# Cross-attention and its output projection as one stage of a decoder layer

**Trace summary.** One profiled execution on the slowest core, in us unless ns is written; L12 is line 12 of the kernel. 1 busy time (PEld: TensorE's weight loads), 2 busy tenths in 40 slices (PEclk: granted clock), 3 DMA queues, 4 the chain that ended last, 5 costly groups with the idle time before them and its releaser, 6 DMA issues. The chain is left out here.

```text
span 2784.2 us, 43682 instructions
## 1 busy us (share of the span) xinstructions
PE 2426.0 (87%) x14828; PEld 1803.4 (65%) x14828; DVE 1524.8 (55%) x3692; ACT 1104.5 (40%) x2958; POOL 758.5 (27%) x862
## 2 busy tenths in 40 slices
PE   7978877874999999889999588888978775999998
PEld 6857665764888888768888366666647653444444
DVE  6646653433565566453322487877866444555554
ACT  2112233333565555531111587877862111222221
POOL 2432330000343343200000366656640001222221
PEclk9989988996999999989999798988988887999999
DMA  5447769986344444263332565555624667111110
GB/s 200 174 180 237 221 183 266 262 235 196 126 152 164 135 152 149 85 220 112 107 107 91 115 125 103 101 98 98 121 57 157 159 173 249 38 38 38 44 51 31
DMA packets 217682, 386.27 MB, mean 139 GB/s; under 512 B 103488, under 2 KB 153152, under 8 KB 208736
## 3 DMA queue, kind: packets, MB, share of 16 engines
q1 hardware_dynamic: 202288, 352.68, 45.2%
q0 software_dynamic: 3808, 14.68, 1.8%
q10 hardware_dynamic: 11456, 17.33, 1.8%
HBM read 257.10 MB, written 127.55 MB: 138 GB/s over the span
## 5 line engine op out<-in xcount | busy, mean ns | idle before, releaser
L1550 PE MATMUL x_turned_p<-x_ident,x_scaled 112*125 112x112 f32 x1536 | 289.1, 302 | 37.1 <-POOL x_scaled L1472 36.6
L1453 ACT ACTIVATE x_prob<-x_biased,x_least 112x375 f32<-112x375 f32 x512 | 304.8, 599 | 16.4 <-DVE x_least L1507 14.4
L1550 PEld LDWEIGHTS x_turned_p<-x_ident,x_scaled 112*125 112x125 f32 x1536 | 261.7, 213 | 69.3 <-POOL x_scaled L1472 48.4
L1537 PE MATMUL x_score<-x_k,x_q 96*112 96x376 f32 x512 | 231.3, 455 | 54.9 <-DVE x_least L1507 27.9
L1507 DVE CUSTOM_DVE_ANT_0 x_biased<-x_score,x_hide 112x375 f32<-112x375 f32 x512 | 269.9, 545 | 0.3 <-issue 0.3
L1787 POOL TENSOR_TENSOR f_h<-f_gated,f_upped 128x512 f32<-128x512 f32 x84 | 98.9, 1178 | 587.0 <-ACT f_gated L1769 585.7
L768 ACT ACTIVATE s_prob<-s_biased,s_least 112x112 f32<-112x112 f32 x512 | 193.0, 379 | 154.2 <-DVE s_least L875 152.1
L833 POOL TENSOR_TENSOR s_scaled<-s_prob,s_inverse 112x448 f32<-112x448 f32 x128 | 136.3, 1065 | 315.1 <-PE s_turned_p L958 255.8
L1472 POOL TENSOR_SCALAR x_scaled<-x_prob,x_inverse 112x375 f32<-112x375 f32 x384 | 220.9, 592 | 0.0
L1537 PEld LDWEIGHTS x_score<-x_k,x_q 96*112 96x112 f32 x512 | 101.6, 199 | 136.4 <-issue 90.0
L1437 DVE COPY x_probT<-x_turned_p 125x336 f32<-125x336 f32 x256 | 129.4, 506 | 69.9 <-PE x_turned_p L1550 66.6
(11 more groups left out here) (215 smaller groups left out, 6136.7 us busy)
## 6 DMA issues: line engine op xcount, KB each, us to landing
s_ctx<-in_ctxT SPq DMA_DIRECT2D x16, 1504.0 KB, 6.5
x_q<-cross_q SPq DMA_DIRECT2D x48, 448.0 KB, 10.9
x_k<-cross_kT SPq DMA_DIRECT2D x48, 376.0 KB, 5.4
x_parts<-q_x_parts SPq DMA_DIRECT2D x14, 1024.0 KB, 5.5
k_x_parts<-x_parts SPq DMA_DIRECT2D x14, 1024.0 KB, 13.4
k_inner_raw<-in_w_inner SPq DMA_DIRECT2D x14, 1024.0 KB, 8.5
v_x_parts<-x_parts SPq DMA_DIRECT2D x14, 1024.0 KB, 11.8
cross_q<-c_qT_parts POOLq DMA_DIRECT2D x14, 1024.0 KB, 6.0
```

Source lines behind the costliest of these rows:

```text
L1453: act.activation(prob[u.i][:, j, :], biased[u.i][:, j, :], ACT.Exp, bias=least[u.i][:, j:j + 1], scale=-1.0, accum_out=total[u.i][:, j:j + ...
L1537: pe.matmul(score[j][0:S, 0:S2P], q_in[at.i][:, QUADS * g + j, :], k_in[at.i][:, g // 4 * QUADS + j, :], start=True, stop=True).then_inc(s ...
L1550: ins = pe.transpose(turned_p[h.i][0:SC, c, 0:S], scaled[u.i][:, j, c * SC:(c + 1) * SC], ident[0:S, 0:S])
```

**Timings so far.**

- time, median of 3 (us): 2780.09 (2775.03 to 2803.08)
- the profiled execution (us): 2786.03, span 2784.2
- TensorE busy: 2426.0 us, 87%
- VectorE, ScalarE, GpSimd busy: 55%, 40%, 27%
- mean granted TensorE clock: 0.929
- DMA: 386.27 MB, mean 139 GB/s

**Computes.**

```python
x = x + xattn(layernorm(x), ctx, ctx)      # 32 heads of 32, 8 key/value groups
x = x + ffn(layernorm(x))

# xattn
scores = einsum('bghnd,bgsd->bghns', query, key) / 32 ** 0.5
scores = where(mask, scores, finfo.min)
out = einsum('bghns,bgsd->bghnd', softmax(scores), value)
return out @ w_out.T
# ffn
fake_quant(t): s = max(abs(t)) / 127 per row; clip(round(t / s), -128, 127) * s
gate, up = qlinear(x, w_gate), qlinear(x, w_up)
return qlinear(silu(gate) * up, w_down)
```

**Change tried.** One function replaces the cross-attention stage and the second use of the output stage. It walks through one list of slots, a head in each, on all engines, with the loops written out. Heads' probabilities lie in four groups of buffers and are scaled in place; waits go by head. The attention of 16 heads is taken out of the accumulator as high part and rest, straight into tiles of 128 tokens. When a tile's last batch is done, its projection is spread over 28 slots, one block of three products at a time. Norm and quantisation work on one tile while heads go on: the centred row is quantised, and the reciprocal root of all tiles is taken once at the end. The feed-forward stage finds its row scales on chip, loads five of six weight chunks and the column scales itself, and its loops too are written out.

```diff
+def fused_cross_block(nc, sem, q, k2T, v2, mask, woT, x, x_out, xqT, x_scale, ahead, consts):
+    RING = 4
+    LEAD = 2
+    TURN_LAG = 8
+    COPY_LAG = 9
+    MIX_AT = [(3, 5, 6), (2, 3, 4)]
+    ready = [-(-(t + 1) * P // S) - 1 for t in range(TILES)]
+    begin = [H * (ready[t] + 1) + 19 for t in range(TILES)]
+    TURN_X = 48
+    SLOTS = range(begin[-1] + 56)
...
         # ScalarE
+            for s in SLOTS:
+                h = s - COPY_LAG
+                if 0 <= h < HEADS and h % 2 == 0:
+                    copy_probT(act, copy, h, act_copied)
+                if s < HEADS:
+                    exp(s)
+                n = (s - 31) // HALF_HEADS
+                if (s - 31) % HALF_HEADS == 0 and 0 <= n < HALVES:
+                    take_high(n)
+                t = tile_at(s, 40)
+                if t is not None:
+                    act.wait_ge(step_inverse, t + 1)
+                    act.activation(centred[:, :], centred[:, :], ACT.Identity, bias=round_up[:, 0:1], scale=most[:, 1:2]).then_inc(rounded, 1)
...
         # GpSimd
+            for u in range(SLOTS[-1] // QUADS + 1):
+                if u < HEADS // QUADS:
+                    pool.wait_ge(inverted, u + 1)
...
         # VectorE
+            def add_bias(h):
+                dve.wait_ge(scored, h + 1)
+                if h >= RING * QUADS:
+                    dve.wait_ge(turnp_done, h - RING * QUADS + 1)
...
+            for s in SLOTS:
+                if s < HEADS:
+                    add_bias(s)
+                if s % QUADS == 0 and 1 <= s // QUADS <= HEADS // QUADS:
+                    invert(s // QUADS - 1)
+                h = s - COPY_LAG
+                if 0 <= h < HEADS and h % 2 == 1:
+                    copy_probT(dve, dve.tensor_copy, h, dve_copied)
+                n = (s - 33) // HALF_HEADS
+                if (s - 33) % HALF_HEADS == 0 and 0 <= n < HALVES:
+                    take_rest(n)
+                for half in range(2):
+                    t = tile_at(s, 13 + 16 * half)
+                    if t is not None:
+                        add(t, half)
...
         # TensorE
+            def turn_p(h):
+                u, j = divmod(h, QUADS)
+                pe.wait_ge(scale_done, h + 1)
+                bank = bank_free(("head", h))
+                for c in range(CH):
+                    ins = pe.transpose(turned_p[bank][0:SC, c, 0:S], prob[u % RING][:, j, c * SC:(c + 1) * SC], ident[0:S, 0:S])
+                ins.then_inc(turnp_done, 1)
...
+            for s in SLOTS:
+                if s + LEAD < HEADS:
+                    scores(s + LEAD)
+                if 0 <= s - TURN_LAG < HEADS:
+                    turn_p(s - TURN_LAG)
+                for Q in range(HEADS // QUARTER):
+                    for c in range(CH):
+                        if s == QUARTER * Q + 16 + MIX_AT[Q % 2][c]:
+                            mix(Q, c)
+                for half in range(2):
+                    for k in range(KC):
+                        t = tile_at(s, 16 * half + 3 * k // 2)
+                        if t is not None:
+                            project(t, half, k)
...
-EARLY = 3
+EARLY = 1
...
     # feed-forward stage, loads
+            for c in range(CHUNKS):
+                if c >= EARLY:
+                    sp.dma_start(*inner_load(late, (c - EARLY) * CHUNK_ROWS, gate_up, c, sizes[c])).then_inc(inner_in[c], 16)
+                load_scale(gate_scale, chunk(c), c * CHUNK_ROWS, sizes[c] * P, scale_in[c])
+                load_scale(up_scale, chunk(c), ROWS + c * CHUNK_ROWS, sizes[c] * P, scale_in[c])
...
-        cross_attention_block(nc, sem, cross_q, k2T, v2, mask, cross_attT, consts)
...
-            output_block(nc, sem, "e", cross_attT, x_woT, x1, x2, consts, xqT=xqT, x_scale=x_scale, ahead=loads)
+            fused_cross_block(nc, sem, cross_q, k2T, v2, mask, x_woT, x1, x2, xqT, x_scale, loads, consts)
```

More of the change, by code:

```diff
@@ L1323, in _, with tile_at, parts_of @@
                 turn_q(At(TILES // 2 - 1, 1))
-def cross_attention_block(nc, sem, q, k2T, v2, mask, attT, consts):
+def fused_cross_block(nc, sem, q, k2T, v2, mask, woT, x, x_out, xqT, x_scale, ahead, consts):
+    HEADS = B * H
+    RING = 4
+    LEAD = 2
+    TURN_LAG = 8
+    COPY_LAG = 9
+    QUARTER = 2 * QUADS
+    HALF_HEADS = H // 2
+    HALVES = 2 * B
+    ATT = 3
+    MIX_AT = [(3, 5, 6), (2, 3, 4)]
+    TINY = QMIN_SCALE * EPS ** 0.5
+    ready = [-(-(t + 1) * P // S) - 1 for t in range(TILES)]
+    begin = [H * (ready[t] + 1) + 19 for t in range(TILES)]
+    TURN_X = 48
+    SLOTS = range(begin[-1] + 56)
+    def tile_at(s, offset):
+        return begin.index(s - offset) if s - offset in begin else None
+    def parts_of(n):
+        token = n // 2 * S
+        first = min(S, P - token % P)
+        parts = [(token // P, token % P, 0, first)]
+        if first < S:
+            parts.append((token // P + 1, 0, first, S - first))
+        return parts
+    parts_until = list(itertools.accumulate(len(parts_of(n)) for n in range(HALVES)))
+    turns = []
+    for s in SLOTS:
+        if 0 <= s - TURN_LAG < HEADS:
+            turns.append(("head", s - TURN_LAG))
+        if tile_at(s, TURN_X) is not None:
+            turns.append(("tile", tile_at(s, TURN_X)))
+    turn_index = {turn: i for i, turn in enumerate(turns)}
     with ExitStack() as ctx:
@@ L1365, in cross_attention_block @@
[L1365 to L1368, removed]
-        block = ctx.enter_context(nc.Block())
[L1370 to L1384, removed]
+        prob = [mem(f"x_prob{i}", [S, QUADS, S2], F32) for i in range(RING)]
@@ new lines, in fused_cross_block @@
+        least = [mem(f"x_least{i}", [S, QUADS], F32) for i in range(RING)]
+        total = [mem(f"x_total{i}", [S, QUADS], F32) for i in range(RING)]
+        inverse = [mem(f"x_inverse{i}", [S, QUADS], F32) for i in range(RING)]
+        carry = mem("x_carry", [S, RING * QUADS], F32)
+        probT = [mem(f"x_probT{i}", [SC, CH, QUADS, 2, S], F32) for i in range(2)]
+        wo_raw, wo_rest = raw_and_rest(nc, ctx, "x_wo", [P, KC, D])
+        wo = [mem("x_wo_high", [P, KC, D], F32R), wo_rest]
@@ new lines, in fused_cross_block @@
+        split = WeightSplitInPlace(sem, "x_w")
+        split.job(woT, wo[0], wo_raw, wo_rest)
+        att_high = [mem(f"x_att{i}_high", [P, KC, P], F32R) for i in range(ATT)]
+        att_rest = [mem(f"x_att{i}_rest", [P, KC, P], F32R) for i in range(ATT)]
+        xsum = [mem(f"x_sum{i}", [P, D], F32) for i in range(2)]
+        bn = mem("x_bn", [P, 12], F32)
+        settle = mem("x_settle", [P, 1], F32)
+        stats = mem("x_stats", [P, TILES, 2], F32)
+        centred = mem("x_centred", [P, D], F32)
@@ new lines, in fused_cross_block @@
+        most = mem("x_most", [P, 2], F32)
+        step = mem("x_step", [P, TILES], F32)
+        root = mem("x_root", [P, 2, TILES], F32)
+        whole = mem("x_whole", [P, D], BF16)
+        result = mem("x_xqT", [P, KC, P], BF16)
+        score = [psum(f"x_score{i}", [P, HALF]) for i in range(QUADS)]
+        with nc.psum_tensor("x_turned_p0", [P, QUADS, P], F32) as turned_p0, nc.psum_tensor("x_turned_p1", [P, QUADS, P], F32) as turned_p1:
+            turned_p = [turned_p0, turned_p1]
+        turned_x = [psum(f"x_turned_x{i}", [P, KC, P], BF16) for i in range(2)]
@@ new lines, in fused_cross_block @@
+        mixed = psum("x_mixed", [P, QUADS, P])
+        acc = psum("x_acc", [P, HALF])
+        fixed_in, hidden, eps_done = sem("x_fixed_in"), sem("x_hidden"), sem("x_eps_done")
+        q_loaded = [sem(f"x_q_in{i}") for i in range(2)]
+        k_loaded = [sem(f"x_k_in{i}") for i in range(2)]
+        v_loaded = [sem(f"x_v_in{i}") for i in range(2)]
+        x_loaded = [sem(f"x_x_in{i}") for i in range(2)]
+        ahead_in = sem("x_ahead_in")
+        scored, bias_done, exp_done = sem("x_scored"), sem("x_bias_done"), sem("x_exp")
@@ L1391, in load_stacked @@
[L1391 to L1399, removed]
@@ L1412, in body @@
[L1412 to L1424, removed]
@@ L1425, in _, with load_k @@
[L1425 to L1437, removed]
+            def load_k(n):
+                for place, part in enumerate((0, 1, 0)):
+                    src = k2T[n // 2, part, n % 2 * P:(n % 2 + 1) * P, :].rearrange("(g d) n -> d g n", d=DH)
+                    sp.dma_start(as32(k_in[n % 2][place * DH:(place + 1) * DH, :, :]), src).then_inc(k_loaded[n % 2], 16)
@@ new lines, in load_q, with load_v @@
+            def load_q(n):
+                for place, part in enumerate((0, 0, 1)):
+                    src = q[part, n % 2 * QUADS:(n % 2 + 1) * QUADS, :, n // 2 * S:(n // 2 + 1) * S].rearrange("m (j d) n -> d (m j) n", d=DH)
+                    sp.dma_start(as32(q_in[n % 2][place * DH:(place + 1) * DH, :, :]), src).then_inc(q_loaded[n % 2], 16)
+            def load_v(b):
+                sp.dma_start(v_in[b % 2][:, :, :].rearrange("p a n -> p (a n)"), v2[b, :, :]).then_inc(v_loaded[b % 2], 16)
@@ new lines, in _ @@
+            split.load(sp)
+            load_x(0)
```

(231 more changed lines are left out.)

181 lines of the change are left out of this document (83 added, 98 removed).

**Forecast.** TensorE was taken to bound the merged stage: 553 us plus 60 is 613 in place of 774, 161 saved, less 14 for feed-forward, net 147, so 2633 us, between 2565 and 2715.

**After the run.** Slower: a run takes 0.58% more time than it did.

The kernel after took 2806.73 us (median, 2788.97 to 2813.75), the kernel before beside it 2786.88 us: a ratio of 1.0058, with a 95% interval of 1.004 to 1.0076. It is slower by some 0.6%, where 147 us less were forecast.

The account below looks back on a forecast made before the run.

Parts of the forecast that it names:

- That TensorE becomes the limit: Merged attention and output stage: TensorE's work sums to 525 us, 1.03 us a head, against 0.90 for VectorE.
- The work of a head: Attention on TensorE: 0.49 us for score and turns plus three mixes of 0.96 us in 16 heads, so 0.67 us.
- a tile's projection and turn: Output stage's TensorE work, to be moved into attention's slack: 182 us within the stage's 240 us.
- The allowance for clusters: Merged stage: because projections come in clusters, 1.08 us a head was taken in place of 1.03, giving 553 us.
- The strongest way to the other side: Merged stage: in-order slots add projection time to a head's chain, 1.5 us a head, 2834 us; slower had chance 0.05.
- The smaller terms: Merged stage's filling, last tile's chain and store, 60 us; feed-forward stage's late weight chunks and scales, 14 us.
- Filling, the last tile's chain and its store: Start and end of the merged stage: 60 us added to the 553 us for heads.
- late loads: Feed-forward stage: one of six weight chunks loaded ahead instead of three, scales late, first tile waits for about 12 MB; 14 us.

**Why the prediction was wrong.**

**The main cause.** The change did fill TensorE, but in bunches: eight projection blocks within 11 of every 16 head slots, partly together with the products with the values, and none in the other five. (A slot is one step of the loop, with one head in it; a block is three products of the projection.) In a slot with a block TensorE needs 1.2 us, or 1.9 with products with the values too, and the other engines wait for it. In a slot with neither it needs half a microsecond, catches up with the others and starves. Of TensorE's 51.5 us of waits in 480 us, 26.4 were for one of the two buffers of turns, 18.8 for heads that GpSimd had yet to scale, and 6.3 for one of the four score buffers. The run of blocks behind such a stretch stood at 1.2 GHz by its first block, in 17 of 17 cases. Of 47.9 us per batch of 32 heads, 5.4 are idle and about 5.3 go to the lower clock. With the same work laid out evenly, one block in every second slot, a batch took 38.9 us at a granted clock of 1.00, and the kernel 2688.7 us beside 2796.1 for the kernel before: 3.9% less, where the change was 0.6% more. With the blocks spread and the products with the values left where they were it took 2706.5 us, so most of the loss is the projection's order.

**That TensorE becomes the limit** was forecast of the merged stage. It holds for the even order, where 37.2 us of work per batch run in 38.9, but not for the order of the change. The idea itself was sound: at the even order's ratio of 0.9613 the kernel would stand at some 2679 us beside the 2786.9 of before, inside the range that was given, 2565 to 2715.

**The work of a head** on TensorE was put at 0.67 us, by rows from an undisturbed stretch. With 13 us for a tile's projection and turn (182 us over 14 tiles, at the clock of 0.86 that they had), a batch with a tile should then be 34.4 us of work; it was 37.2, so these terms were short by 2.8 us. About 1.2 us of that are the products with the values, which the change cuts in halves: 12 sets of 224 columns at 0.58 us a batch, where 6 sets of 448 took 0.96. What makes up the rest was not tested.

**The allowance for clusters is the step that failed.** The prediction saw that "projections come in clusters", and paid 0.05 us a head for it, 1.08 in place of 1.03. Idle time and lost clock came to 10.7 us a batch, 0.33 us a head. So the 1.50 us of a head are 1.16 of work and 0.33 of these. The prediction averaged each engine's work over the stage, where the slots of this order are long for TensorE and then short, and two buffers of turns and four of scores carry only a few heads over. It also kept the clock out of the sum, although the output stage before stood at 0.86.

**Heads alone were not quick either.** The first two batches, ahead of any projection, took 39.7 and 37.2 us from first score to first score, where the kernel before took 28.6 and 29.8, and 38 heads without projection in the middle took 1.36 us each, 16 us of them at the lower clock with TensorE never idle. The splitting of w_out and a wait of 6.1 us for queries fall into the first two batches; which part each cause has, no run tells.

The Trainium skill, page "TensorE: Matmul & The Clock Gate", section "HAM oscillation — how this bites in real kernels", describes a kernel whose short bursts of products alternate with waits for DMA and start at half rate each time, and advises to reorder the loop so that TensorE stays warm. This trace agrees in the pattern, though the waits ahead of its runs of blocks are for other engines and 1.3 us at most: products of 0.40 us took 0.63 us behind a wait of 1.23 us, and the even order alone raised a batch's clock from 0.89 to 1.00. Staying busy was not all of it here, though: for 16 us of heads without projection TensorE was busy without a break and stood at 0.50.

**Three other suspects.** GpSimd's two long passes over a tile were not it: with both on VectorE the kernel took 2796.2 us, a batch stayed at 47.9 us, and 18.8 us of waits for GpSimd became 16.3 us more for VectorE. VectorE's burst of add and statistics was not it either: with it two slots earlier, the kernel took 2801.8 us. And it was not the plain amount of projection: with two of three products left out the kernel took 2731.6 us in one run, still 43 us above the even order with all of them.

**The strongest way to the other side** named in the prediction, 2834 us, was near the outcome, and its 1.5 us a head is what a batch with a tile took. It said that a projection's time adds to a head's chain in coupled, in-order slots. Its number was met, its reason only in part: with the same coupled, in-order slots and the blocks spread, a head took 1.22 us. The prediction gave 0.05 to slower and 0.05 to a time within 1% of before, where it fell.

**The smaller terms held.** Filling, the last tile's chain and its store were put at 60 us; it was 6.9 us from the first score to the first turn and 45.8 from the last head's turn to the first feed-forward product. The feed-forward stage was charged 14 us for its late loads and lost 11.5.

**What to carry to other kernels.**

When work is moved into another stage's slack, sum each engine's time slot by slot, not over the stage: where buffers reach over a few slots only, as here, a slot costs about what its slowest engine costs. Whether deeper buffers would have saved the bunched order was not tried. Lay the added work out evenly before anything else, one piece in every so many steps; here the same products cost 9 us a batch less. A named wait in such a coupled loop tells who came last, not who is the cause: moving that engine's work handed the wait to the next one.

**What the runs showed of the hardware that was not expected.**

The kernel after's groups by line, with operation and shapes (xcount | busy us, mean ns | idle before):

```profile
L1567 POOL TENSOR_SCALAR x_centred<-x_sum,x_stats 128x1024 f32<-128x1024 f32 x14 | 52.0, 3712 | 28.7 <-DVE x_stats L1616 28.7
L1572 POOL TENSOR_SCALAR x_whole<-x_centred 128x1024 bf16<-128x1024 f32 x14 | 50.9, 3632 | 53.8 <-ACT x_centred L1544 53.8
L1563 POOL TENSOR_SCALAR x_prob<-x_prob,x_inverse 112x375 f32<-112x375 f32 x384 | 227.6, 610 | 0.0
L820 POOL TENSOR_SCALAR s_ctx_parts<-s_ctx 128x752 fp32r<-128x752 f32 x64 | 52.4, 820 | 255.5 <-DMA s_ctx<-in_ctxT 255.5
```

On GpSimd a pass over 1024 columns took 3.71 us, 6.1 times a pass over 375 columns, for 2.7 times the columns; one over 752 columns, in an earlier stage, took 0.82 us. The same pass over 1024 columns on VectorE took 0.75 us, and the other one 0.74 in place of 3.63. Spans on GpSimd are rough in this profile, but the last tile's turn bears them out: it waited 6.0 us less with both passes on VectorE, and the rows differ by 5.85. The Trainium skill, page "GPSIMD Engine Reference", section "4.1 Engine selection", calls one-input elementwise work on GpSimd roughly line-rate; here it was 4.9 times VectorE's time, and the measurement decides. Why the longer pass costs more per column stays open. VectorE at work beside it is not the reason: the passes took 3.71 to 3.72 us throughout, the last one too, while VectorE stood idle.

TensorE's clock was the other surprise. A full engine did not bring the higher level: it was busy 15.95 of 15.95 us with scores, turns and products with the values, at a granted clock of 0.50. And one wait alone did not take it away: in the even order TensorE's longest wait in a batch is 1.3 us, as long as those of the bunched order, and the batch stays at 1.00.
